# The last chunk of a shared feed-forward moved behind the expert loop, with the next layer's first gathers and norms in the same block

**Profile.** How to read it: one execution, slowest core, us unless ns; L and a number is a source line. 1 busy time by engine, 2 the same in 40 slices (tenths; PEclk the granted TensorE clock), 3 DMA queues, 4 the chain that set the end, 5 groups by cost and what they waited for, 6 DMA issues and landing times. The chain is left out here.

```text
span 969.8 us, 18105 instructions
## 1 busy us (share of the span) xinstructions
PE 843.3 (87%) x6059; PEld 650.1 (67%) x6059; DVE 533.0 (55%) x1392; ACT 322.1 (33%) x941; POOL 265.1 (27%) x409
## 2 busy tenths in 40 slices
PE   2689999999998966899999999997079999999995
PEld 1467878878777732455665899997057777777773
DVE  3356666666665437887211133333237878778752
ACT  1134555555553521101001121211014445445442
POOL 8101001011010020000570000000337768768643
PEclk8589999999998978999999999999569999999997
DMA  7787686786873067910010177877422222222200
GB/s 180 198 185 203 173 196 181 188 199 168 191 174 82 3 222 292 277 34 1 23 36 12 59 238 247 283 254 262 131 57 73 64 77 81 74 78 68 62 11 10
DMA packets 104314, 129.63 MB, mean 134 GB/s; under 512 B 35417, under 2 KB 82939, under 8 KB 104127
## 3 DMA queue, kind: packets, MB, share of 16 engines
q1 hardware_dynamic: 100352, 123.36, 44.7%
q0 software_dynamic: 3072, 5.06, 2.1%
q10 hardware_dynamic: 816, 0.26, 0.1%
HBM read 91.35 MB, written 39.59 MB: 135 GB/s over the span
## 5 line engine op out<-in xcount | busy, mean ns | idle before, releaser
L407 DVE TENSOR_REDUCE neg_max<-psum 112x1 f32<-112x375 f32 x256 | 127.7, 540 | 45.0 <-PE psum L502 44.3
L352 ACT ACTIVATE probsT<-psum 125x448 f32<-125x448 f32 x192 | 98.3, 548 | 82.3 <-PE psum L514 81.9
L502 PE MATMUL psum<-k_pack,q_pack 96*112 96x376 f32 x256 | 105.4, 421 | 16.7 <-DMA q_pack<-q_parts_dram 14.6
L1416 POOL TENSOR_TENSOR x_less<-x3n,bd_rows 112x256 f32<-112x256 f32 x128 | 95.4, 780 | 4.2 <-DVE x3n L1621 4.2
L1379 POOL DMA_INDIRECT expert_rows<-expert_results,slot x32 | 33.9, 1060 | 187.0 <-issue 187.0
L514 PE MATMUL psum<-q_pack,k_pack 98*125 98x224 f32 x384 | 83.5, 276 | 0.6 <-ACT probsT L352 0.6
L1491 ACT ACTIVATE diff<-diff 112x256 f32<-112x256 f32 x128 | 51.8, 407 | 74.0 <-DVE diff L1628 74.0
L514 PEld LDWEIGHTS psum<-q_pack,k_pack 98*125 98x125 f32 x384 | 70.0, 190 | 4.1 <-ACT probsT L352 1.0
L300 POOL TENSOR_TENSOR x_bo<-x_all,bo_rows 112x256 f32<-112x256 f32 x16 | 11.7, 729 | 217.1 <-DVE x_all L426 217.1
L502 PEld LDWEIGHTS psum<-k_pack,q_pack 96*112 96x112 f32 x256 | 46.9, 184 | 32.7 <-DMA q_pack<-q_parts_dram 20.5
L815 ACT ACTIVATE gated<-psum_b 128x448 f32<-128x448 f32 x32 | 17.4, 544 | 145.9 <-PE psum_b L1136 145.9
(11 more groups left out here) (280 smaller groups left out, 1712.0 us busy)
## 6 DMA issues: line engine op xcount, KB each, us to landing
k_pack<-k_parts_dram SPq DMA_DIRECT2D x48, 375.0 KB, 5.7
k_parts_dram<-k_parts SPq DMA_DIRECT2D x16, 750.0 KB, 5.3
w1e<-in_L_ffn_ew SPq DMA_DIRECT2D x20, 512.0 KB, 4.0
w3e<-in_L_ffn_ew SPq DMA_DIRECT2D x20, 512.0 KB, 4.8
w2e<-in_L_ffn_ew SPq DMA_DIRECT2D x20, 512.0 KB, 5.8
ctx_sb<-in_ctx SPq DMA_DIRECT2D x16, 375.0 KB
ctxT_dram<-ctxT SPq DMA_DIRECT2D x16, 375.0 KB, 5.8
ctxT_c<-ctxT_dram SPq DMA_DIRECT2D x16, 375.0 KB, 3.2
```

The lines of the kernel that those rows point to most:

```text
L352: act.activation(probsT[:, n // UNITS_Q % QUADS, n % UNITS_Q], turned_bank(n), ACT.Exp).then_inc(exp_ready, 1)
L407: dve.tensor_reduce(neg_max[:, r % 2, h:h + 1], score_bank(n)[:, 0:S], AX, ALU.max, negate=True).then_inc(rowmax_ready, 1)
L502: pe.matmul(score_bank(n)[:, 0:SE], q_pack[0:PACK, r % RING, h // PER_GROUP, h % PER_GROUP], k_pack[0:PACK, r % RING, h // PER_GROUP], sta ...
L1416: pool.tensor_tensor(x3_less[:, e], x3n[:], w.bd2_rows[:, e], ALU.subtract).then_inc(s["x3_less_ready"], 1)
```

**Timings so far.**

| | before |
|---|---|
| median of 3 runs | 969.86 us (966.85 to 976.08) |
| profiled execution: time, span | 971.69 us, 969.8 us |
| TensorE (PE) busy | 843.3 us (87%) |
| VectorE (DVE) busy | 533.0 us (55%) |
| ScalarE (ACT) busy | 322.1 us (33%) |
| GpSimd (POOL) busy | 265.1 us (27%) |
| mean granted TensorE clock | 0.939 |

**Task.**

```python
def _swiglu(x, w1, w3, w2):
    return jax.nn.silu(x @ w1) * (x @ w3) @ w2
...
    idxs, ys = jax.vmap(per_expert)(jnp.arange(n_experts), ew1, ew3, ew2)
    out = jnp.zeros_like(flat).at[idxs.reshape(-1)].add(ys.reshape(-1, Dx))
    shared = jax.vmap(lambda w1, w3, w2: _swiglu(flat, w1, w3, w2))(sw1, sw3, sw2)
    out = out + shared.mean(0)
    return out.reshape(Bx, Tx, Dx)
...
    x = x + _L0_ffn_ref(_layernorm(x, axis=-1), L0_ffn_gate_w, L0_ffn_gate_b, L0_ffn_ew1, L0_ffn_ew3, L0_ffn_ew2, L0_ffn_sw1, L0_ffn_sw3, L0_ffn_sw2)
    x = x + _L1_xattn_ref(_layernorm(x, axis=-1), ctx_1024, L1_xattn_w_sim, L1_xattn_b_sim, L1_xattn_W_qv, L1_xattn_b_qv)
```

**Change tried.** Four things change:

1. Chunk 3 of the shared feed-forward (`HELD`) leaves its place ahead of the expert loop. On TensorE, ScalarE and VectorE it stands behind the loop, at the end of the same block.
2. The buffers of layer 2's gathers, sums and norms become an object that both blocks share (`EncoderRows`). At the end of the feed-forward block, GpSimd gathers tiles 0, 1 and 2 after the loop's transfers have landed, and VectorE adds the expert rows of tiles 0 and 1 and norms them between the instructions of chunk 3. Layer 2 starts without that work. Setting up the bias row moves from ahead of layer 2's loop into its first pass.
3. In layer 2's passes the transpose of tile b+2 and its copy stand earlier (ahead of `hidden(b)` on TensorE), and the norm stands at the end of the pass before.
4. To make room in SBUF, the buffers of the expert loop share memory with `logitsT`, and the zeros that are stored to HBM are one row read five times over.

```diff
@@ routed_ffn
+    HELD = CHUNKS - 1
...
         @block.gpsimd
                 pool.wait_ge(down_loaded[p], 16 * (pair_count + 1))
+            pool.sem_inc(const_step, 1)
+            pool.memset(encoder.eps[:], EPS).then_inc(const_step, 1)
+            pool.wait_ge(const_step, 18)
+            for b in range(2):
+                encoder.gather(pool, b, slot, result_rows)
+            encoder.power(pool, 0, minus_half)
+            encoder.gather(pool, 2, slot, result_rows)
+            encoder.power(pool, 1, minus_half)
...
         @block.scalar
-            with act.Fori(1, CHUNKS) as c:
+            with act.Fori(1, HELD) as c:
...
                     copy_rowsT(2 * i + p + 1)
+            for u in range(UNITS):
+                gate(HELD, u)
...
         @block.vector
-            with dve.Fori(SEARCH_CHUNKS, CHUNKS) as c:
+            for c in range(SEARCH_CHUNKS, HELD):
...
                 copy_result(i, b, 1)
+            for u in range(UNITS):
+                gate(HELD, u)
+                if u == UNITS // 2:
+                    encoder.add(dve, 0, weight, x_all)
+                    encoder.tile_stats(dve, 0, x_all)
+                if u == UNITS // 2 + 1:
+                    encoder.add(dve, 1, weight, x_all)
+                    encoder.tile_stats(dve, 1, x_all)
+                if u == UNITS // 2 + 2:
+                    encoder.norm(dve, 0, x_all)
+            for k in range(CHUNK_TILES):
+                add_shared(HELD, k)
+                if k == 0:
+                    encoder.norm(dve, 1, x_all)
...
         @block.tensor
-            with pe.Fori(SEARCH_CHUNKS, CHUNKS) as c:
+            for c in range(SEARCH_CHUNKS, HELD):
+                ups(c)
+                downs(c)
...
-            pe.wait_ge(down_added, B)
+            pe.wait_ge(down_added, CHUNK_TILES * HELD)
             rows_transposed(0, 0, 0)
...
                 result_transposed(b)
+            ups(HELD)
+            pe.wait_ge(rowsT_copied, 2 * pair_count + 1)
+            pe.wait_ge(result_copied, 2 * pair_count)
+            downs(HELD)
@@ second_layer
         @block.scalar
                 if is_batch(b):
                     copy_x3T(b)
+                if is_batch(b + 2):
+                    copy_encT(b + 2)
                 if is_batch(b + 1):
                     exp_scores(b + 1)
...
                     relu_a(b - 1)
-                if is_batch(b + 2):
-                    if is_batch(b):
-                        wait(act, s["diff_ready"], ET * b + 2)
-                    copy_encT(b + 2)
...
         @block.vector
-            add_experts(0); stats_enc(0); norm_enc(0)
             dve.wait_ge(w.loaded, 16 * w.DMAS)
             weigh_enc(0)
-            add_experts(1); stats_enc(1)
...
-                if is_batch(b + 2):
-                    norm_enc(b + 2)
...
                     weigh_enc(b + 2)
+                if is_batch(b + 3):
+                    norm_enc(b + 3)
...
         @block.tensor
             def enc_transposed(b):
...
-                wait(pe, s["diff_ready"], ET * (b - 2) + 2)
+                wait(pe, s["diff_ready"], ET * (b - 2))
...
                 if t == 1:
-                    wait(pe, s["encT_copied"], min(b + 2, B))
+                    wait(pe, s["encT_copied"], min(b + 3, B))
...
                 if is_batch(b):
                     x3_transposed(b)
+                if is_batch(b + 2):
+                    enc_transposed(b + 2)
+                if is_batch(b):
                     hidden(b)
...
-                if is_batch(b + 2):
-                    enc_transposed(b + 2)
```

More of the change, by code:

```diff
@@ L584, in _, with routed_ffn @@
             bodies(body)
-def routed_ffn(nc, x_all, ident, minus_half, ln, slot_rows, result_rows, gate_w, gate_b, ew1, ew3, ew2, sw1, sw3, sw2, start_next):
+def routed_ffn(nc, x_all, ident, minus_half, ln, slot_rows, result_rows, gate_w, gate_b, ew1, ew3, ew2, sw1, sw3, sw2, start_next, encoder):
     T, B, D = x_all.shape
@@ L637, in routed_ffn @@
         first_order = sb("first_order", [T, E]); slot_base = sb("slot_base", [T, E])
-        logitsT = sb("logitsT", [E, B * T])
+        early_late = sb("early_late", [P, B * T])
         marks = sb("marks", [T, B, E], BF16)
@@ L651, in routed_ffn, with unit_part @@
         w1e = sb("w1e", [P, 2, KD, F]); w3e = sb("w3e", [P, 2, KD, F]); w2e = sb("w2e", [P, 2, FC, D])
[L652 to L655, removed]
+        logitsT = early_late[0:E]
+        def unit_part(first, n):
+            return early_late[:, first * UNIT:(first + n) * UNIT].rearrange("p (n u) -> p n u", n=n)
+        rowsT, gated_e, hidden_e, resultT = unit_part(0, KD), unit_part(KD, 2), unit_part(KD + 2, FC), unit_part(KD + 2 + FC, KD)
+        rows = sb("rows", [SP_ROWS, 2, ROWS, D]); result = sb("result", [SP_ROWS, 2, ROWS, D])
+        zero_rows = sb("zero_rows", [P, D])
         before_unit = sb("before_unit", [T, EU]); own_unit = sb("own_unit", [T, EU]); unit_row = sb("unit_row", [T, EU])
@@ L707, in _ @@
                 for c in range(ZERO_DMAS):
-                    sp.dma_start(dram[c * P * ZERO_ROWS:(c + 1) * P * ZERO_ROWS, :].rearrange("(p z) d -> p z d", z=ZERO_ROWS), zero_rows[:]).then_inc(zero_stored, 16)
-            sp.dma_start(result_rows[ZERO_ROW:ZERO_ROW + 1, :], zero_rows[0:1, 0, :]).then_inc(zero_stored, 16)
+                    sp.dma_start(dram[c * P * ZERO_ROWS:(c + 1) * P * ZERO_ROWS, :].rearrange("(p z) d -> p z d", z=ZERO_ROWS), bcast(zero_rows[:].unsqueeze(1), [P, ZERO_ROWS, D])).then_inc(zero_stored, 16)
+            sp.dma_start(result_rows[ZERO_ROW:ZERO_ROW + 1, :], zero_rows[0:1, :]).then_inc(zero_stored, 16)
             def load_up(e, p):
@@ L1175, in _, with ups @@
                     rank_marks(3 + BITS + after_search)
-            with pe.Fori(SEARCH_CHUNKS, CHUNKS) as c:
+            def ups(c):
                 for u in range(UNITS):
@@ L1179, in _, with downs @@
                     up(c, u, 1)
+            def downs(c):
                 for k in range(CHUNK_TILES):
@@ L1218, in result_transposed @@
                 ins.then_inc(result_filled, 1)
-            pe.wait_ge(down_added, B)
+            pe.wait_ge(down_added, CHUNK_TILES * HELD)
             rows_transposed(0, 0, 0)
-            with pe.Fori(0, pairs_held(pe)) as i:
+            pair_count = pairs_held(pe)
+            with pe.Fori(0, pair_count) as i:
                 a, b = 2 * i, 2 * i + 1
@@ L1239, in _, with __init__, gather, power @@
                 result_transposed(b)
+            ups(HELD)
+            pe.wait_ge(rowsT_copied, 2 * pair_count + 1)
+            pe.wait_ge(result_copied, 2 * pair_count)
+            downs(HELD)
+class EncoderRows:
+    TOP, RING = 2, 4
+    ADDED = TOP + 1
+    def __init__(self, sb, sem, T, D):
+        self.rows = sb("expert_rows", [T, 2, self.TOP, D]); self.enc = sb("enc", [T, 2, D])
+        self.stats = sb("enc_stats", [T, self.RING, 6]); self.mv = sb("enc_mv", [T, self.RING, 2])
+        self.var = sb("enc_var", [T, self.RING]); self.rstd = sb("enc_rstd", [T, self.RING]); self.eps = sb("eps_row", [T, 1])
+        self.gathered = [[sem(f"gathered{p}{k}") for k in range(self.TOP)] for p in range(2)]
+        self.added = sem("rows_added"); self.mv_ready = sem("enc_mv_ready"); self.var_ready = sem("enc_var_ready")
+        self.rstd_ready = sem("enc_rstd_ready"); self.enc_ready = sem("enc_ready")
+    def gather(self, pool, b, slot, result_rows):
+        wait(pool, self.added, self.ADDED * (b - 1))
+        for k in range(self.TOP):
+            pool.indirect_dma_start(self.rows[:, b % 2, k], None, result_rows[:, :], bass.IndirectOffsetOnAxis(slot[k][:, b:b + 1], 0),
+                                    bounds_check=result_rows.shape[0] - 1, oob_is_err=True).then_inc(self.gathered[b % 2][k], 16)
+    def power(self, pool, b, minus_half):
+        r = b % self.RING
+        pool.wait_ge(self.mv_ready, b + 1)
+        pool.tensor_tensor(self.var[:, r:r + 1], self.mv[:, r, 1:2], self.eps[:], ALU.add).then_inc(self.var_ready, 1)
+        pool.wait_ge(self.var_ready, b + 1)
+        wait(pool, self.enc_ready, b - self.RING + 1)
+        pool.tensor_tensor(self.rstd[:, r:r + 1], self.var[:, r:r + 1], minus_half[0:self.var.shape[0], 0:1], ALU.pow).then_inc(self.rstd_ready, 1)
+    def add(self, dve, b, weight, x_all):
+        for k in range(self.TOP):
+            wait(dve, self.added, self.ADDED * b + k)
+            dve.wait_ge(self.gathered[b % 2][k], 8 * (b - b % 2) + 16)
+            dve.scalar_tensor_tensor(out=x_all[:, b, :], in0=self.rows[:, b % 2, k], scalar=weight[k][:, b:b + 1],
+                                     in1=x_all[:, b, :], op0=ALU.mult, op1=ALU.add).then_inc(self.added, 1)
+    def tile_stats(self, dve, b, x_all):
+        dve.wait_ge(self.added, self.ADDED * b + self.TOP)
+        dve.bn_stats(self.stats[:, b % self.RING], x_all[:, b, :]).then_inc(self.added, 1)
+        dve.wait_ge(self.added, self.ADDED * (b + 1))
+        wait(dve, self.var_ready, b - self.RING + 1)
```

(56 more changed lines are left out.)

**Predicted.** TensorE was taken to bound both stages around the change, standing almost idle for 29.6 us between them. Terms -23 + 5.5 + 2.5 - 3 - 3 = -21 gave 949 us, 938 to 960 in 8 of 10 cases.

**Outcome.** The edit saved 2.8% of the run time.

The changed kernel takes 942.98 us (median of 4 runs, 939.57 to 945.72). The kernel before, timed beside it, takes 971.81 us. The ratio is 0.9719, with a 95% interval from 0.9684 to 0.9753: 2.8% faster. The profiled execution took 945.72 us, with a span of 944.0 us.

The account below looks back on a forecast made before the run.

Parts of the forecast that it names:

- The hole closes by 23 us: Between expert loop and layer 2's first scores: chunk 3 hides landing, gathers and norms; 29.6 us idle shrinks to near 7.
- the change of block: Between chunk 3's end and layer 2's first scores: 4.2 us stay, from about 681.8 to 686.0 us.
- Ahead of the expert loop 5.5 us are lost, and 2.5 us to the clock: Before the expert loop: TensorE, free at 508 us, waits for rows until near 513.5; a clock fall costs 2 to 3.
- The shorter gap gives back 3 us of clock in layer 2: Layer 2's start: clock stood at 0.50 until about 721 us; a shorter gap may return part, taken as 3 us.
- The new pass order is worth 3 us: Layer 2's passes: the transpose fills the 7.2 us wait for x3T ahead of the hidden layer, saving 3 us.
- The strongest rival: Layer 2: earlier copy delays exp, tighter order adds 1.8 us to each of 16 passes; 980 us; slower given 0.03.

**Why the prediction was right, and where its terms missed.**

**The main cause.** Behind the expert loop TensorE had 29.6 us with nothing but one transpose to do, while the loop's last transfers landed, GpSimd drained its queue, and gathers and norms for layer 2 ran. The shared feed-forward's last chunk, 38 us of matmuls that don't depend on that chain, was moved behind the loop, and the chain's gathers and norms were moved beside it. The hole shrank to 4.1 us: 25.5 of the 25.8 us by which the profiled span fell, the other terms cancelling among themselves. Both moves are needed. With the chunk alone moved the kernel took 957.7 us, with the gathers alone moved 959.3, with both 943.0, and with neither some 970 to 972. The two single kernels hold the new pass order (2.6 us) and the new memory (2.8 us) as well. Estimated without these 5.4 us, the chunk alone brings 0.0127 x 969.7 - 5.4 = 6.9 us, the gathers alone 0.0113 x 969.7 - 5.4 = 5.6, and the two together 0.0281 x 971.8 - 5.4 = 21.9. Each figure is good to some 3 to 4 us, the width to either side of its ratio's interval, and each holds the bias row's later place too. Each alone hides one part of the chain, or merely runs it elsewhere, and leaves the rest open.

**What the prediction read past in that gap.** It took the chain's end to be the norm, the transpose and the bias row. The scores' operand was ready at 699.4 us, and the last 4.95 us of the 29.6 went to GpSimd, whose last two constants stood behind its gathers and the powers of its norms (1/sqrt of the variance); TensorE waits for them before its first scores. With the chunk alone moved this wait was still 2.9 us long, and moving the gathers took it away. So part of the gain may have a cheaper cause: in the kernel before, the two constants set ahead of the gathers should let the scores start up to 4.95 us earlier, by these rows. No run tested that.

**The hole closes by 23 us.** Right in kind and 2.5 us small: it closed by 25.5. What would be left was put at 7 us, of which 4.2 for the change of block, counted from the landing of the last load, put at 681.8 us, to the new block at 686.0. That term was mis-sized, because it was read as a fixed cost. The load landed at 682.4, GpSimd's waits took until 683.1, and its drain took 2.69 us of the rest. After, a drain of 3.81 us lies beside chunk 3, and the change of block costs 0.3 us. Part of that came back in a wait which the prediction didn't have: the context for the first scores is asked for only when layer 2 begins, as before, but now nothing covers its landing. The scores wait for it 1.8 us longer than for their other operand (678.6 to 680.4).

**Ahead of the expert loop 5.5 us are lost, and 2.5 us to the clock,** as TensorE, without the chunk, is done before the loop's first rows have landed. Right in kind, and too high by 2.6 us. TensorE waits 4.8 us for the rows, where it stood 0.6 us before, so 4.2 are lost in place of 5.5. The loop takes 128.8 us in place of 127.6, so 1.2 are lost in place of 2.5: the granted clock fell to half, the loop's first group of four up matmuls took 1.29 us, and from 515 us on such a group took 0.64. Together 5.4 us, against the 8 predicted.

**The shorter gap gives back 3 us of clock in layer 2.** This step failed: in layer 2's first passes the granted clock stood at half until about 722 us before, and a shorter gap was to spare part of that. The clock gave nothing back. These are the windows after (length, busy us of PE, PEld, DVE, ACT and POOL, granted clock, DMA share, GB/s):

```profile
677.00:681.00 4.00, 0.99 (x4) 0.65 (x5) 0.58 (x2) 0.36 (x1) 1.14 (x4) 1.00 0.64 174
681.00:685.00 4.00, 2.50 (x10) 1.34 (x8) 1.64 (x4) 1.72 (x3) 0.00 (x0) 0.57 0.59 164
685.00:689.00 4.00, 2.54 (x10) 2.29 (x11) 1.42 (x6) 1.32 (x4) 1.67 (x3) 0.50 0.47 146
...
697.00:701.00 4.00, 1.69 (x12) 1.22 (x11) 2.90 (x8) 0.69 (x3) 2.56 (x5) 1.00 0.35 96
701.00:705.00 4.00, 3.83 (x23) 3.52 (x23) 2.48 (x7) 1.28 (x5) 4.00 (x6) 0.63 0.00 0
705.00:709.00 4.00, 4.00 (x20) 3.47 (x20) 0.16 (x1) 1.16 (x5) 3.40 (x6) 0.52 0.07 4
```

Layer 2 now starts at the full 2.4 GHz, but its first matmuls are sparse, and by 685 us the clock has fallen to 1.2 GHz. From the first scores to the first sum of attention's output and its input takes 16.5 us against 18.2 before, a gain of 1.7 (17.3 in the second profile of the kernel before, so up to 0.9 of it may be chance). Then, behind a second sparse stretch (697 to 701), the clock falls again, and the first full pass (from that sum to the next) takes 16.6 us against 13.75 before, a loss of 2.8. So the clock costs about 1 us more where 3 were to come back.

**The new pass order is worth 3 us,** as the transpose of a later tile fills TensorE's wait for the transposed norm ahead of the hidden layer. Right in the mechanism and, as far as the runs can tell, in size: that wait is 7.2 us in 16 passes in the old order and 4.5 in the new one, 2.7 less, and an even pass is 14.96 us long in the old order and 14.76 in the new, 2.6 us over 13 passes. With the old order put back the kernel took 945.6 us, 2.6 more, though the intervals of the two ratios overlap.

**Not in the sum: the memory.** The shared buffers and the single row of zeros looked like bookkeeping. With them alone the kernel before took 968.1 us against 971.6, a ratio of 0.9971, so 2.8 us less. Of these the traces show 0.86: VectorE's twelve norms beside GpSimd's shorter memset took 4.18 us in all five profiles with the new memory and 5.03 and 5.04 in the two without. Where the other 2 us come from stays open.

**The strongest rival, that the tighter order lengthens each of the 16 passes by 1.8 us,** didn't come: the passes are 0.2 us shorter, but for the first full one, which was long with the old order too. The forecast, 949 us, was 6 us high: the hole closed 2.5 us further, the loss ahead of the loop was 2.6 us smaller and the memory brought 2.8 us that weren't counted, against 4 us of clock in layer 2, where 3 were to come back and 1 was lost. That makes 3.9 us; the rest is less than the 6 us by which single runs of the changed kernel lie apart. Errors of 7.9 us one way and 4 the other partly cancelled, which was luck.

**What to carry to other kernels.**

Work that nothing waits for is best kept for the place where the critical engine would stand still, and it pays in full only if the whole chain that made the engine wait is started beside it: here one move alone was worth 6 to 7 us, both together about 22. Before a gap at a stage's end is written down as the fixed cost of changing stages, look at which engine arrived last and what it did; a drain or a wait of a side engine can be hidden. Read which instruction ends the last wait of the gap, too: here it was a constant on a side engine, not the chain of gathers and norms itself. Then look at what the new first instruction of the next stage waits for: loads that the old gap covered now stand open.

**What the runs showed of the hardware.**

- GpSimd's drain at the end of the block takes 2.69 us in the four profiles in which no gather and power stand ahead of it in the block (the kernel before, twice; the memory part alone; chunk 3 alone moved), and 3.81 us in the three in which they do.
- Layer 2's clock falls a second time in all three profiled kernels with chunk 3 behind the loop, and its first full pass takes 16.6, 16.6 and 19.3 us. In both profiles of the kernel before and with the gathers alone moved that pass takes 13.75 us; with the memory part alone it takes 15.2 us, in between, and there the clock fell a second time as well, for a shorter stretch (granted 0.50 from 720 to 723 us). The sparse stretches ahead of it look alike (1.6 to 2.4 of 4 us busy). What makes the difference wasn't found.
- The first gather of 112 rows, from its issue to the sum that uses it, takes 3.6 us alone and 6.6 to 7.0 us beside 1.5 MB of loads.
- GpSimd's power (1/sqrt of the variance) on 112 x 1 elements takes 0.58 us by itself and 2.62 us beside VectorE's addition of two rows of 2048 elements (2.28 us), in the kernel before and with the memory part alone (2.63).
